# A semaphore of its own for the key weights, and one GpSimd operation for two in a threshold search

## The edit

The two loads of the key weights and their bias count on a new semaphore, `key_in`, and the kvT matmul waits for these two. The other three loads (gamma, beta, router weights) stay on `kv_in`, and ScalarE's wait ahead of the router weights' split has the count of three loads. In GpSimd's half of the search the comparison of the count and the multiplication by the width are one `tensor_scalar` with two operations, the width being its second operand, one value per partition.

```diff
-            kv_in=sem("kv_weights_arrived"),
+            kv_in=sem("kv_weights_arrived"), key_in=sem("kv_key_weights_arrived"),
...
-        sp.dma_start(kv_wk[:], i["kv_WkT"]).then_inc(g["kv_in"], 16)
-        sp.dma_start(g["kv_bk"][:], i["kv_bk"].unsqueeze(1)).then_inc(g["kv_in"], 16)
+        sp.dma_start(kv_wk[:], i["kv_WkT"]).then_inc(g["key_in"], 16)
+        sp.dma_start(g["kv_bk"][:], i["kv_bk"].unsqueeze(1)).then_inc(g["key_in"], 16)
...
-        pe.wait_ge(g["kv_in"], 80)
+        pe.wait_ge(g["key_in"], 32)
         pe.matmul(bank[:, 6, :], kv_wk[:], ctxT[:], start=True, stop=True).then_inc(kvT_p, 1)
...
                 pool.wait_ge(cnt_s, len(BY_SCALAR) * n + k + 1)
-                step(pool.tensor_scalar(chosen[:, own], cnt[:, own], float(N - 2 * TOP), None, ALU.is_le))
-                step(pool.tensor_tensor(chosen[:, own], chosen[:, own], width[:, n, own], ALU.mult))
+                step(pool.tensor_scalar(chosen[:, own], cnt[:, own], float(N - 2 * TOP), width[:, n, own], ALU.is_le, ALU.mult))
                 step(pool.tensor_tensor(low[:, own], low[:, own], chosen[:, own], ALU.add))
...
-        act.wait_ge(g["kv_in"], 80)
+        act.wait_ge(g["kv_in"], 48)
```

## The program it belongs to

```python
# graph layer: the part that the change touches
sim = jnp.einsum('bhnd,bhmd->bnm', Q, K) / (jnp.sqrt(jnp.float32(d)) * H)
k = max(1, int(n * TOP_K_RATIO))                   # 153 of 512
threshold = jax.lax.top_k(sim, k)[0][:, :, -1:]
sparse_mask = (sim >= threshold).astype(sim.dtype)
A_learned = jax.nn.sigmoid(sim) * sparse_mask
A_learned = (A_learned + jnp.swapaxes(A_learned, -1, -2)) * 0.5
...
x = x + jnp.tanh(g_xattn[0]) * _L0_xattn_ref(ctx_512, _layernorm(x, axis=-1), ...)
x = x + jnp.tanh(g_ffn[0]) * _L0_ffn_ref(_layernorm(x, axis=-1), ...)      # MoE, 8 experts and a shared one
# a later layer, whose key projection is computed early
kv = k_v @ W_k.T + b_k
```

## Where the time went without the edit

| what | value |
| --- | --- |
| time, median of 3 runs | 451.86 us (451.08 to 452.47) |
| span of the profiled execution, slowest core | 449.1 us |
| spans of the eight cores | 444.6 to 449.1 us |
| TensorE, VectorE, ScalarE, GpSimd busy | 80%, 61%, 47%, 31% of the span |
| router weights: issue | 9.72 us |
| key weights (kv_wk): issue, time to landing | 5.75 us, 6.6 us |
| search on VectorE | 20.20 to about 65.5 us |
| search on ScalarE and GpSimd | 25.19 to about 73.9 us |
| first MoE gate matmul | 89.09 us |

### Its profile

The page is one execution under the profiler, slowest core; times in us unless marked ns, Lnnn a source line. Parts: engine busy times, 40 slices in busy tenths (PEclk is TensorE's granted clock), DMA queues, the critical chain, the costliest instruction groups (busy, mean ns, idle before and its releaser), DMA issues.

```text
span 449.1 us, 5557 instructions; the slowest of 8 cores (444.6 to 449.1 us)
## 1 busy us (share of the span) xinstructions
PE 361.1 (80%) x1894; PEld 306.6 (68%) x1894; DVE 275.5 (61%) x627; ACT 212.8 (47%) x365; POOL 141.2 (31%) x324
## 2 busy tenths in 40 slices
PE   3500005499999999999999989799759699999997
PEld 1100005378888888888888768589749699999995
DVE  0799994843845534634642868652676965775653
ACT  1388878635345544532312254752054654543520
POOL 1357774522023044050200044383042702432310
PEclk9855555679999999999999996599696978999999
DMA  5900000492332133033033000067950019433001
GB/s 132 326 7 1 1 1 0 104 302 113 142 140 89 54 140 129 12 140 142 0 142 140 0 1 0 2 206 148 212 101 2 1 31 339 193 144 139 1 1 47
DMA packets 10109, 42.95 MB, mean 96 GB/s; under 512 B 3050, under 2 KB 3498, under 8 KB 7082
## 3 DMA queue, kind: packets, MB, share of 16 engines
q1 hardware_dynamic: 9728, 40.27, 28.0%
q0 software_dynamic: 352, 2.33, 1.6%
HBM read 37.31 MB, written 0.52 MB: 84 GB/s over the span
## 4 chain that ended last, share of the span: by engine, by line
PE 67%; POOL 9%; DVE 7%; issue 5%; SPq 4%; DMA 4%; ACT 3%; POOLq 0%; DVEq 0%; ACTq 0%
PE bank L559 36%; PE bank L582 16%; PE bank L1368 3%; PE bank L1462 3%; DMA router_w<-in_router_w 2%; POOL gr_chosen L430 2%; POOL gr_low L431 2%; SPq L1239 2%; POOL gr_mid L433 2%; POOL gr_chosen L429 2%; DVE xT_hi L1219 2%; PE bank L1420 2%; PE bank L1447 1%; PE bank L976 1%; PE bank L880 1%
## 5 line engine op out<-in xcount | busy, mean ns | idle before, releaser
L214 POOL TENSOR_TENSOR unit_lo<-unit_raw,unit_hi 128x1024 fp32r<-128x1024 f32 x18 | 45.0, 2503 | 102.9 <-ACT unit_hi L205 102.9
L631 DVE TENSOR_TENSOR hidden<-bank,silu 128x512 f32<-128x512 f32 x28 | 19.2, 690 | 75.1 <-PE bank L559 42.5
L559 PE MATMUL bank<-xT_hi,unit_hi 128*128 128x512 f32 x160 | 63.7, 398 | 1.4 <-DVE xT_lo L775 1.4
L559 PE MATMUL bank<-xT_lo,unit_hi 128*128 128x512 f32 x160 | 63.4, 396 | 0.0
L559 PE MATMUL bank<-xT_hi,unit_lo 128*128 128x512 f32 x160 | 63.2, 395 | 0.0
L214 DVE TENSOR_TENSOR unit_lo<-unit_raw,unit_hi 128x1024 fp32r<-128x1024 f32 x36 | 49.5, 1410 | 10.9 <-ACT unit_hi L209 10.7
L364 PE MATMUL bank<-ident,gr_sim 128*128 128x128 f32 x32 | 7.4, 424 | 46.9 <-DVE gr_sim L500 46.9
L582 PE MATMUL bank<-unit_hi,h_hi 128*128 128x512 f32 x112 | 43.6, 390 | 0.0
L582 PE MATMUL bank<-unit_lo,h_hi 128*128 128x512 f32 x112 | 43.6, 389 | 0.0
L582 PE MATMUL bank<-unit_hi,h_lo 128*128 128x512 f32 x112 | 43.6, 389 | 0.0
L601 ACT ACTIVATE h_hi<-hidden 128x512 fp32r<-128x512 f32 x28 | 17.6, 630 | 47.6 <-DVE hidden L631 47.6
(11 more groups left out here) (283 smaller groups left out, 848.7 us busy)
## 6 DMA issues: line engine op xcount, KB each, us to landing
unit_raw<-in_moe_w SPq DMA_DIRECT2D x10, 1536.0 KB, 7.5
unit_raw<-in_mlp_w SPq DMA_DIRECT2D x8, 1536.0 KB, 7.6
at_K<-h_hi SPq DMA_DIRECT2D x8, 256.0 KB, 4.5
unit_hi<-in_values POOLq DMA_DIRECT2D x1, 1056.0 KB, 7.2
unit_lo<-in_values POOLq DMA_DIRECT2D x1, 1056.0 KB, 9.8
x<-in_x SPq DMA_DIRECT2D x4, 256.0 KB, 5.5
at_raw<-in_WqT SPq DMA_DIRECT2D x1, 1024.0 KB, 6.6
at_raw<-in_WkT SPq DMA_DIRECT2D x1, 1024.0 KB, 10.7
```

What stands on the lines that cost most here:

```text
L214: return eng.tensor_tensor(g["w_lo"][u % 2][:, part], g["raw"][raw_of(u)[0]][:, part], g["w_hi"][u % 2][:, part].bitcast(F32), ALU.subtract)
L559: last = pe.matmul(to, w[:, at:at + P], a[:, d, :], start=m == 0 and (k == 0 or not more), stop=m == len(passes) - 1 and not more)
L631: dve.tensor_tensor(g["hid"][:, q % 2, :], g["bank"][:, 2 * (q % 2) + 1, :], g["sil"][:, q % 2, :], ALU.mult)\
```

## On the chip

Run time went down by 1.6%.

The changed kernel takes 444.75 us (median of 4 runs, 444.19 to 445.98), beside 452.17 us (451.08 to 454.14) for the kernel before in the same comparison. The ratio is 0.9835, 95% interval 0.9804 to 0.9867: some 7.4 us faster. The span of the slowest core, core 2 in both profiles, went from 449.1 to 442.6 us, 6.5 us.

A forecast was written before the change was run, and what follows sets the result against it. With VectorE's wait for GpSimd gone, TensorE's turns were taken to bind; the first addition at 72.5 instead of 77.94 us saves 5.4 us, and all that follows moves too: 451.86 - 5.4 = 446.5 us, range 444.5 to 449.3.

The forecast's parts named there:

- The start of the search: ScalarE's half of the threshold search starts about 4.7 us sooner, as the kvT matmul stops waiting 4.83 us for router weights.
- The rate of the search: In GpSimd's search, halving both tiles falls from 1.96 to 1.7 to 1.8 us, saving 3 to 6 us in 24.
- The overlap of the two parts: Both parts give 8 to 11 us, more than VectorE's 7.04 us wait for GpSimd, so VectorE masks without a wait.
- the wait to be removed: VectorE's wait for GpSimd's half of the threshold search, taken as only 7.04 us.
- The sum: Whole kernel: 451.86 - 5.4 = 446.5 us, about 1.6 us of VectorE's wait being given to TensorE.
- TensorE binds: After the masks, TensorE's four turns in a row hold VectorE's first addition until 72.5 us, instead of 77.94.
- The feared side: In the MoE's first unit TensorE's clock rises later; 50 matmuls at 358 instead of 227 ns cost 6.6 us, ending at 453.1.

## Afterwards

### Why the prediction was right, and where it was too small

The prediction was 446.5 us in a range of 444.5 to 449.3, faster with 0.91. 444.75 us lies in the range, but only 0.25 us above its lower end. The saving was put at 5.4 us and measured at 7.4.

**The main cause.** Before, VectorE stood idle for 7.0 to 10.5 us, by core, at the end of its own threshold search, until GpSimd had finished the other two tiles. Now it waits for GpSimd on no core, and it starts to add turned tiles 6.25 us after its first mask instead of 13.81 us, in the mean of the eight cores. The larger share comes from the semaphore: on a second chip, with it alone that distance was 7.55 us and the kernel 5.3 us faster, with the fused operation alone 9.39 us and 3.5 us faster, and with both 6.21 us and 7.5 us faster.

**The start of the search: right.** The step was that ScalarE's search starts 4.7 us sooner once the kvT matmul no longer waits for router weights which it doesn't read. On the profiled core ScalarE's first count moved from 25.19 to 20.02 us, of which some 0.4 us is an earlier start of everything.

**The rate of the search: right.** The step was that GpSimd's shorter chain can't give all of its 13.6 us, as the round trip between ScalarE and GpSimd would bind, so that two tiles' halving goes from 1.96 to 1.7 to 1.8 us and the search gains 3 to 6. It went from 1.96 to 1.78 us in most halvings, and the search from 48.5 to 43.75 us. One halving of one tile in the timelines of ScalarE and GpSimd, core 2 after, without the rows of the other tile and of the counts' reading:

```profile
39.85 0.72 ACT L392 ACTIVATE gr_junk<-gr_sim,gr_mid 128x512 bf16<-128x512 f32 x1
...
40.76 0.29 POOL L429 TENSOR_SCALAR gr_chosen<-gr_cnt,gr_width 128x1 f32<-128x1 f32 x1
41.13 0.19 POOL L430 TENSOR_TENSOR gr_low<-gr_low,gr_chosen 128x1 f32<-128x1 f32 x1
41.41 0.19 POOL L432 TENSOR_TENSOR gr_mid<-gr_low,gr_width 128x1 f32<-128x1 f32 x1
...
41.63 0.72 ACT L392 ACTIVATE gr_junk<-gr_sim,gr_mid 128x512 bf16<-128x512 f32 x1
```

The round trip of one tile is 0.91 us from the start of its count to GpSimd's comparison and 0.87 us from there to its next count. Two reasons keep the gain below 13.6 us. The removed 0.28 us comes back in part, as the fused operation takes 293 ns where the plain comparison took 207. And the two tiles are under way at the same time, so what a trip gets shorter by, 0.17 to 0.18 us, counts once for a halving and not once for each tile: about 4 us in 24. The other part of the 4.75 us, about 0.85 us, is not the shorter chain at all but the search's end before VectorE's masks start; that is told below.

**The overlap of the two parts: right.** The step was that the two parts offer 8 to 11 us, more than VectorE's wait, and that TensorE's turns then bind. Together the parts took 7.6 us from the distance between VectorE's first mask and its first addition of a turned tile; the semaphore alone took 6.3 and the fused operation alone 4.4. On the profiled core the addition started at 71.91 us where 72.5 was forecast, after a wait of 1.43 us for TensorE where about 1.6 was forecast; relative to the first mask the saving is 12.43 - 6.82 = 5.6 us, against 5.4 forecast. With a quarter of the turns left out, the wait fell to 0.39 us and the distance to 5.8 us, 1.0 us below that of the cores that had waited longest.

**Too small for the eight cores: the wait to be removed, read from one core.** The sum took 7.04 us as the wait, which is that of core 2, the core whose page was read. For that core it held, but it was the smallest of all, and the mean was 8.4 us.

Waits of VectorE in the kernel before, 60 to 80 us, core 4 (total, times, longest us):

```profile
DVE gr_sim L500 <- POOLq L434: 10.5, 1, 10.5
```

and the same core's matmul that held the search back there:

```profile
22.12 2.08 PE L353 MATMUL bank<-ctxT,gr_kv_wk 128*128 128x512 f32 x2 [8.57 <-DMA router_w<-in_router_w]
```

Router weights that landed 2 us later on core 4 than on core 2 put its search and its wait later by that much. After the change ScalarE's search starts 45.1 us before VectorE's first mask on every core, and the distances from that mask to the addition lie within 1.4 us of each other. So the first MoE matmul came 6.0 us sooner on core 2, but 8.6 us on core 4 (91.30 to 82.66) and 6.9 us in the mean of the eight.

**Where 5.4 became 7.4 us.** Core 2 was the slowest in both profiles. Its distance fell by 5.6 us; everything on it began another 0.4 us earlier, and from the first MoE matmul to the end it took 0.5 us less, two terms that the forecast didn't have and the change doesn't explain. That makes the 6.5 us of the spans. The last 0.9 us lies in which executions were profiled: in every execution for which both are on record the time is 1.8 us more than the longest span, so the profile before belongs, by this estimate, to an execution of about 450.9 us, 1.3 below the median, and the one after (444.37 us) is 0.4 below. An execution before in which a core with a longer wait was the slowest would gain more than this one; that such executions make the median is likely, but not shown. The interval of the saving, 6.0 to 8.9 us, holds the 6.5 us as well.

**TensorE binds: right for five of the eight cores.** On cores 1, 5 and 7 VectorE waits at most 0.12 us for TensorE, on the others 0.9 to 1.4 us. The granted clock there tells why. Windows of core 1 after (busy us of TensorE's matmuls, its weight loads, VectorE, ScalarE and GpSimd, then the granted clock):

```profile
68.00:69.50 1.50, 1.50 (x9) 1.50 (x9) 1.50 (x3) 0.23 (x2) 0.00 (x0) 0.52 0.00 0
69.50:71.00 1.50, 1.50 (x15) 1.50 (x15) 1.50 (x3) 0.00 (x0) 0.00 (x0) 1.00 0.00 0
```

and of core 2 after:

```profile
68.00:69.50 1.50, 1.50 (x9) 1.50 (x8) 1.50 (x3) 0.00 (x0) 0.00 (x0) 0.50 0.00 0
69.50:71.00 1.50, 1.50 (x9) 1.50 (x8) 0.98 (x2) 0.00 (x0) 0.00 (x0) 0.50 0.00 0
```

On core 1 the clock goes from 0.5 to 1.0 of full speed (1.2 to 2.4 GHz) at about 69.5 us, in the middle of the turns, and 15 matmuls fit where core 2 does 9. Its 32 take 5.21 us instead of 6.56. In the kernel before, the turns came in two bursts of some 3.7 us with 4.6 us between them on the profiled core. The overview page of the Trainium skill (Trainium Architecture — The Big Picture, section What this means for kernel authors) says that TensorE runs at 1.2 or 2.4 GHz depending on recent activity; the trace agrees, with both levels inside one burst.

**The feared side: it happened in small.** The way to a slower kernel was that this clock would rise later in the first MoE unit, which was priced at 6.6 us, for 50 matmuls at 358 instead of 227 ns. On core 2 it didn't: the first 24 matmuls of the unit took 8.45 us after and 8.60 before, and the next 24 took 5.61 and 5.62. But on core 0 the clock rose 2.8 us after the unit's first matmul before, and 6.1 us after it in the changed kernel. The same stretch of the unit there (columns as above, for DMA its share and GB/s behind the clock), before and after:

```profile
92.20:95.20 3.00, 3.00 (x14) 2.44 (x13) 2.57 (x1) 0.02 (x1) 1.49 (x1) 1.00 0.97 272
86.40:89.40 3.00, 3.00 (x8) 2.32 (x8) 2.55 (x1) 0.01 (x1) 1.46 (x1) 0.50 0.99 309
```

Its first 24 matmuls took 8.59 us instead of 7.07, and core 3 lost 1.3 us in the same way. In the mean of the eight cores it was 8.15 instead of 7.71 us. That 0.4 us accounts for what separates the 6.9 us by which the first MoE matmul came sooner from the 6.5 us by which the mean span fell. Whether it is the new rhythm of the turns that lets the clock rise later wasn't tried. As for the price, 358 ns was core 2's average over those first 24, in which the clock rises; in the rows a matmul starts 0.43 us after the one before it at the lower level and 0.23 us at the upper.

### What to carry to other kernels

A shared semaphore makes its consumer wait for the last load that counts on it: look at which load ended the wait, and whether the consumer reads it. When two engines work in parallel toward one meeting point, the gains on the later one are capped by the other's arrival and then by the next queue behind them, so price two shortenings together, not each by itself. And read the wait that is to be removed on every core: here it was 7.0 us on the core of the page and up to 10.5 us on others. The same holds for a danger that one core's rows seem to rule out: the later rise of the clock was absent on that core and cost another one 1.5 us.

### What the runs showed of the hardware

GpSimd's tiny operations took three times as long beside two-input operations of VectorE. In the kernel before, core 2, these are two operations of 128x1 beside VectorE's first masks:

```profile
65.51 1.42 DVE L500 SCALAR_TENSOR_TENSOR gr_sim<-gr_sim,gr_low,gr_sig 128x512 f32<-128x512 f32 x2
65.65 0.66 POOL L430 TENSOR_TENSOR gr_chosen<-gr_chosen,gr_width 128x1 f32<-128x1 f32 x1
66.39 0.58 POOL L431 TENSOR_TENSOR gr_low<-gr_low,gr_chosen 128x1 f32<-128x1 f32 x1
67.05 0.19 POOL L433 TENSOR_TENSOR gr_mid<-gr_low,gr_width 128x1 f32<-128x1 f32 x1
```

They took 0.66 and 0.58 us instead of 0.19 to 0.20, each ending at about the end of a mask. All eight cores have two such operations there, of 0.51 to 0.72 us. That adds about 0.85 us to a search still running there. It fits the lengths of the search: 44.4 to 44.8 us with the fused operation alone, where the masks overlap it, and 43.7 to 43.8 us with both parts, where it ends before the first mask. The Trainium skill (GPSIMD Engine Reference, section Specifications) says that GpSimd shares its SBUF interfaces with VectorE and that contention arises with VectorE instructions that have two SBUF inputs. The trace agrees: the masks read two SBUF tiles. VectorE's own counting operations, one input each, ran beside some 45 us of search and in the kernel before no operation of GpSimd's search beside them took over 0.24 us on any core.

The second find is that the same matmuls, started after the same idle time of 47.5 us, met the rise of the clock 2.9 us into the burst on core 1 and 5.8 us into it on core 2; over the eight cores it was 2.9 to 6.1 us. What sets that moment wasn't tried.
